# Three 3x3 convolutions as sixteen 32x32 products per tap, from images that stay on chip

**Profiler page.** How to read it: one execution, slowest core, us unless ns; L and a number is a source line. 1 busy time by engine, 2 the same in 40 slices (tenths; PEclk the granted TensorE clock), 3 DMA queues, 4 the chain that set the end, 5 groups by cost and what they waited for, 6 DMA issues and landing times.

```text
span 127.4 us, 2276 instructions
## 1 busy us (share of the span) xinstructions
PE 102.6 (80%) x884; PEld 47.3 (37%) x884; DVE 67.0 (53%) x162; ACT 36.7 (29%) x78; POOL 48.5 (38%) x53
## 2 busy tenths in 40 slices
PE   6820459999999999999999999998980699959800
PEld 2200128512543554645365454532230124523500
DVE  5479773711586594678864479675124001322372
ACT  4310240002403202222311312212242025974781
POOL 6299999000000000475089037409410000444860
PEclk9975555559999999999999999999999779985995
DMA  3999999995999993019827954996999194942426
GB/s 118 367 216 321 304 224 205 212 143 103 232 199 222 205 213 76 0 40 232 203 55 184 220 125 132 229 255 162 255 229 238 32 245 120 238 127 82 167 86 247
DMA packets 11507, 23.13 MB, mean 181 GB/s; under 512 B 4584, under 2 KB 5224, under 8 KB 11496
## 3 DMA queue, kind: packets, MB, share of 16 engines
q1 hardware_dynamic: 10600, 20.13, 65.4%
q0 software_dynamic: 896, 2.85, 9.4%
HBM read 13.32 MB, written 2.98 MB: 128 GB/s over the span
## 4 chain that ended last, share of the span: by engine, by line
PE 48%; DVE 18%; DMA 15%; SPq 8%; ACT 4%; issue 3%; POOL 1%; DVEq 0%; ACTq 0%
PE conv_ps L932 25%; DMA q_dram<-qpad 8%; SPq L333 7%; PE turn_ps L976 6%; DVE r_exp L597 6%; DMA rep<-q_dram 4%; PE sconv_ps L992 3%; PE gate_ps L1008 3%; DMA x<-in_x 3%; DVE r_wgt L610 2%; PE turn_ps L1015 2%; PE gate_ps L886 2%; PE turn_ps L886 2%; PE sconv_ps L886 2%; POOL ratio L309 1%
## 5 line engine op out<-in xcount | busy, mean ns | idle before, releaser
L932 PE MATMUL conv_ps<-rep,w_mat 128*32 128x512 f32 (+2 forms) x408 | 38.3, 508 | 6.7 <-DMA rep<-pad 4.8
L932 PE MATMUL conv_ps<-rep,mixed 128*32 128x512 f32 x192 | 26.5, 648 | 0.0
L327 POOL TENSOR_TENSOR pad<-conv,x 128x512 f32<-128x512 f32 x5 | 6.4, 1276 | 39.8 <-DVE conv L679 39.8
L932 PEld LDWEIGHTS conv_ps<-rep,w_mat 128*32 128x32 f16 (+1 forms) x408 | 12.7, 109 | 23.5 <-issue 11.1
L503 ACT ACTIVATE levels<-conv_ps,bn_bias,bn_scale 128x512 uint8<-128x512 f32 (+1 forms) x17 | 12.6, 750 | 25.1 <-PE conv_ps L932 24.1
L309 POOL TENSOR_SCALAR ratio<-levels,out_ratio 128x512 f32<-128x512 uint8 (+1 forms) x6 | 9.0, 1501 | 21.2 <-ACT levels L503 21.2
L411 POOL MEMSET rep<- 32x4624 f32 x4 | 15.7, 3972 | 0.1
L751 DVE CAST qpad<-levels 128x512 f16<-128x512 uint8 x8 | 3.9, 493 | 17.0 <-ACT levels L503 17.0
L665 DVE TENSOR_REDUCE stats<-turn_ps 128x16 f32<-128x512 f32 x16 | 10.3, 685 | 3.7 <-PE turn_ps L976 3.4
L761 DVE SCALAR_TENSOR_TENSOR total<-ratio,x 128x512 uint8<-128x512 f32 (+1 forms) x9 | 6.3, 703 | 9.3 <-POOL ratio L309 8.7
L1015 PE MATMUL turn_ps<-idle 128*128 128x512 f16 x24 | 10.1, 560 | 1.2 <-DVE idle L562 1.2
(11 more groups left out here) (119 smaller groups left out, 105.0 us busy)
## 6 DMA issues: line engine op xcount, KB each, us to landing
rep<-in_x_pad SPq DMA_DIRECT2D x9, 577.0 KB, 16.0
rep<-pad SPq DMA_DIRECT2D x36, 135.8 KB, 4.1
x<-in_x SPq DMA_DIRECT2D x4, 512.0 KB, 10.5
out<-conv SPq DMA_DIRECT2D x7, 256.0 KB, 2.1
rep<-q_dram SPq DMA_DIRECT2D x6, 288.5 KB, 4.9
rep<-pad POOLq DMA_DIRECT2D x12, 135.8 KB, 4.3
rep<-in_x_pad SPq DMA_DIRECT2D x3, 306.0 KB, 7.7
rep<-q_dram POOLq DMA_DIRECT2D x3, 288.5 KB, 4.6
```

Source lines behind the costliest of these rows:

```text
L932: mm = nc.tensor.matmul(conv_ps[n % 3][C * j:C * (j + 1), 0:n_rows * W], lhs, rows, start=(a == 0 and term == 0), stop=(a == 2 and term == ...
```

**Old kernel.**

| what | us |
|---|---|
| time, median of 2 runs | 137.66 (135.99 and 139.33) |
| time of the profiled execution | 129.23 |
| its span on the core | 127.4 |
| TensorE matmul busy | 102.6 |
| VectorE, ScalarE, GpSimd busy | 67.0, 36.7, 48.5 |
| mean granted TensorE clock, of full speed | 0.88 |

**Computes.**

```python
# first block: weights mixed per image out of 16 experts
p = mean(x, (2, 3)); h = relu(bn(p @ rw1.T)); g = sigmoid(bn(h @ rw2.T))
w = einsum('be,eoihw->boihw', softmax(g @ rw3.T + rb3), experts)
out = conv3x3_per_image(x, w)
out = out * sigmoid(bn(relu(bn(mean(out, (2, 3)) @ ca_w1.T)) @ ca_w2.T))    # per channel
sp = concat([mean(out, channel), max(out, channel)])
x = out * sigmoid(bn(conv7x7(sp, sa_w))) + x                                # per pixel
# second block: weights rounded to 8 bits, activations clipped and rounded to 255 steps
out = pact(bn(conv3x3(x, wquant(w1))), a1)
out = pact(bn(conv3x3(out, wquant(w2))), a2)
return pact(requant(out, a3 / 255) + requant(x, a3 / 255), a3)
```

**Modification.** No shifted copies are made, and q does not go through DRAM. Each tap of a 3x3 kernel is 16 products of 32 channels x 32 channels x (up to) 512 pixels, one on each 32x32 tile of TensorE; a shift is a view into the stored image, cut at the border. The images are taken in two units of eight. Layout A (`xa`, `qa`) has one whole image per 32 partitions, layout B (`conv`, `y`, `xb`) half an image; each convolution reads one and leaves the other in four PSUM banks (`conv_ps[row]`). Between the stages all four banks are emptied, by ScalarE and VectorE in turn. x is loaded twice, once per layout, and the halves of y exchange a border row by DMA. The mixed weights of a unit come from 24 products into one tile and are copied by ScalarE and VectorE, nine taps wide. The order of the stages is first (unit 0, 1), second (0, 1), third (0, 1). The weights and experts are arranged on the host.

```diff
-        rep = sb("rep", [P, G, J, PADPIX])
-        conv_ps = [pb(f"conv_ps{i}", [P, HALF]) for i in range(3)]
...
+        xa = sb("xa", [P, G, PIX])
+        xb = sb("xb", [P, UNITS, Q, HALF])
+        y = sb("y", [P, UNITS, Q, YROWS * W])
+        qa = sb("qa", [P, G, PIX], F16)
+        conv_ps = [pb(f"conv_ps{i}", [P, HALF]) for i in range(Q)]
...
-            def copies_of_x(g, done, first=0, end=SPAN):
-        def copy_of_y(queue, g, k, j):
-        def q_to_dram(queue, g):
-        def copies_of_q(queue, g):
-                        nc.gpsimd.memset(image16(LAST, j)[0:3 * C, 0:PADW:PADW - 1, :], 0.0).then_inc(copy_zero, 1)
-                nc.gpsimd.memset(rep[3 * C:P, g, :, :], 0.0).then_inc(zero_rep, 1)
...
+            load_group(0)
+            sp.dma_start(params_sb[:, :], params).then_inc(par_in, 16)
+            load_group(1)
+            sp.dma_start(ex[:, :, :].rearrange("p k f -> p (k f)"), experts).then_inc(ex_in, 16)
+            for g in range(2, G):
+                load_group(g)
+            for i in range(2):
+                for dst, src in ((w_raw, w_rows), (w_cols, w_turned)):
+                    four = bass.AP(src.tensor, i * C * C * TAPS, [[0, Q], [C * TAPS, C], [1, C * TAPS]])
+                    sp.dma_start(dst[:, i, :], four).then_inc(w_in, 16)
+            sp.dma_start(band[:, :, :, :].rearrange("p a u c -> p (a u c)"), band_rows).then_inc(band_in, 16)
+            for u in range(UNITS):
+                for s in range(2):
                     for h in range(2):
+                        sp.dma_start(xb[quad(2 * s + h), u, :, :], x_b[u, s, h]).then_inc(xb_in[u], 16)
+            for u in range(UNITS):
+                wait_y(sp, u)
+                if u == 0:
+                    sp.wait_ge(border_ok, 2)
+                for s in range(2):
+                    top, low = quad(2 * s), quad(2 * s + 1)
+                    sp.dma_start(y[top, u, :, W * (ROWS + 1):W * (ROWS + 2)], y[low, u, :, W:2 * W]).then_inc(halo_in[u], 16)
+                    sp.dma_start(y[low, u, :, 0:W], y[top, u, :, W * ROWS:W * (ROWS + 1)]).then_inc(halo_in[u], 16)
+            for u in range(UNITS):
+                for r in range(Q):
+                    sp.wait_ge(res_ok, Q * u + r + 1)
+                    for s in range(2):
+                        for h in range(2):
+                            sp.dma_start(out_b[u, s, h][:, r, :], conv[quad(2 * s + h), u, r, :]).then_inc(out_done, 16)
+            sp.wait_ge(out_done, 16 * UNITS * Q * 4)
...
+            def route_mixed(u):
+                act.wait_ge(mix_mm, u + 1)
+                for r in range(Q):
+                    src = turn_ps[quad(0), 0:3 * 256].rearrange("p (a k r f) -> p r a k f", a=3, k=OB, r=Q)[:, r]
+                    dst = mixed[quad(r), u, :, 0, :].rearrange("p a (k f) -> p a k f", k=OB)
+                    nc.scalar.activation(dst, src, ACT.Copy).then_inc(mixed_act, 1)
...
+            for u in range(UNITS):
+                sum_x(2 * u)
+                sum_x(2 * u + 1)
+                route_hidden(u)
+                route_gate(u)
+                route_softmax(u)
+                route_mixed(u)
+            for r in (0, 2):
+                empty_first(0, r)
+            chan_hidden(0)
+            chan_gate(0)
+            chan_scale(0)
+            for r in (0, 2):
+                empty_first(1, r)
+            spatial_gate(0)
+            chan_hidden(1)
+            chan_gate(1)
+            chan_scale(1)
+            spatial_gate(1)
+            act.wait_ge(bn_ok, 1)
+            for u in range(UNITS):
+                for i in (0, 2):
+                    quantise(1, u, i)
+            quantise(2, 0, 0)
+            quantise(2, 0, 2)
+            finish(0, 0)
+            finish(0, 1)
+            quantise(2, 1, 0)
+            quantise(2, 1, 2)
+            finish(0, 2)
+            finish(0, 3)
+            for r in range(Q):
+                finish(1, r)
...
+            def gates(u):
+                spatial_gate(u)
+                spatial_spread(u, 0)
+                spatial_spread(u, 1)
+                for r in range(Q):
+                    apply_gate(u, r)
+                    if r + 2 < Q:
+                        spatial_spread(u, r + 2)
+                    if not y_by_pool(r):
+                        add_x(u, r)
...
+            sum_x(1)
+            route_diag(0)
             route_gate(0)
             route_max(0)
             route_softmax(0)
             route_matrix(0)
             sum_x(2)
             sum_x(3)
             route_diag(1)
+            route_mixed(0)
             route_gate(1)
             route_max(1)
             route_softmax(1)
             route_matrix(1)
+            clip_constants()
             weight_rows()
+            weight_scales()
+            weight_integers(0)
+            weight_integers(1)
+            weight_terms()
+            bn_factor()
+            bn_constants()
+            band_mean()
+            route_mixed(1)
+            empty_first(0, 1)
+            empty_first(0, 3)
+            chan_gate(0)
+            for r in range(Q):
+                pixel_stats(0, r)
+            empty_first(1, 1)
+            empty_first(1, 3)
+            chan_gate(1)
+            gates(0)
+            for r in range(Q):
+                pixel_stats(1, r)
+            gates(1)
+            second_inputs(0)
+            second_inputs(1)
+            results(0)
+            results(1)
...
+            def first_product(u, tap, col, row, start, stop):
+                s, h = divmod(col, 2)
+                a, b = tap
+                top = 1 if (h, a) == (0, 0) else 0
+                low = ROWS - 1 if (h, a) == (1, 2) else ROWS
+                left, right = max(0, 1 - b), min(W, W + 1 - b)
+                src = xa[quad(row), 2 * u + s, :].rearrange("p (y x) -> p y x", x=W)
+                rows = ROWS * h + a - 1
+                dst = conv_ps[row][quad(col), :].rearrange("p (y x) -> p y x", x=W)[:, top:low, left:right]
+                return nc.tensor.matmul(dst, mixed[quad(row), u, a, b, s::2],
+                                        src[:, rows + top:rows + low, left + b - 1:right + b - 1], start=start, stop=stop)
...
+            def tap_products(kind, u, n):
+                tap = CENTRE if n == 0 else OTHERS[n - 1]
+                if n == 0 and kind == 0:
+                    pe.wait_ge(mixed_act, 4 * (u + 1))
+                    pe.wait_ge(mixed_dve, 8 * (u + 1))
+                if n == 0 and kind == 1:
+                    wait_y(pe, u)
+                    pe.wait_ge(w1_ok, 1)
+                if n == 3 and kind == 1:
+                    pe.wait_ge(halo_in[u], 16 * 4)
+                if n == 0 and kind == 2:
+                    pe.wait_ge(q_ok, Q * (u + 1))
+                    pe.wait_ge(w2_ok, 1)
+                if n == 0 and stage(kind, u):
+                    last, v = STAGES[stage(kind, u) - 1]
+                    for i in range(Q):
+                        pe.wait_ge(*emptied(last, v, i))
                 terms = 2 if kind == 2 else 1
                 for term in range(terms):
+                    for col in range(Q):
+                        for row in range(Q):
+                            start, stop = n == 0 and term == 0, n == TAPS - 1 and term == terms - 1
+                            if kind == 0:
+                                mm = first_product(u, tap, col, row, start, stop)
+                            elif kind == 1:
+                                mm = second_product(u, tap, col, row, start, stop)
+                            else:
+                                mm = third_product(u, tap, col, row, term, start, stop)
+                            if stop and col == Q - 1:
+                                mm.then_inc(conv_mm, 1)
...
+            early = conv_ps[0][:, :]
             pe.wait_ge(idle_ok, 1)
+            keep_warm(14, early)
             route_hidden(0)
+            keep_warm(1, early)
             route_gate(0)
+            keep_warm(2, early)
             route_logits(0)
+            keep_warm(4, early)
             route_spread(0)
+            keep_warm(1, early)
+            route_mix(0)
+            keep_warm(6, early)
+            for n in range(TAPS):
+                tap_products(0, 0, n)
+                if n == 1:
+                    route_hidden(1)
+                if n == 3:
+                    route_gate(1)
+                if n == 4:
+                    route_logits(1)
+                if n == 6:
+                    route_spread(1)
+            turn_scales()
+            route_mix(1)
+            for n in range(TAPS):
+                tap_products(0, 1, n)
+                if n == 1:
+                    chan_hidden(0)
+                if n == 2:
+                    chan_gate(0)
+                if n >= 5:
+                    turn_pixels(0, n - 5)
+            keep_warm(8, gate_ps[:, :])
+            spatial_conv(0)
+            chan_hidden(1)
+            chan_gate(1)
+            for r in range(Q):
```

(133 more changed lines are left out.)

940 lines of the change are left out of this document (263 added, 677 removed).

**After the run.** The kernel now needs 7.0% more time.

| | before | after |
|---|---|---|
| median time, us | 135.18 (10 runs, 133.54 to 139.33) | 145.61 (11 runs, 143.13 to 147.01) |
| time of the profiled execution | 129.23 | 145.92 |
| its span | 127.4 | 143.9 |

The change makes the kernel slower: the ratio is 1.070, interval 1.058 to 1.082. It is formed from the faster runs of each kernel alone; the medians give 1.077.

What follows compares the result with a forecast made beforehand. The prediction took TensorE to bound the kernel's middle and copying both sides. Start 18, first stage pair 27, gates 18, second pair 22, third pair 21 and tail 11 made 117 us, range 104 to 134.

Steps and rivals of the forecast that it cites:

- the first pair: First stage, units 0 and 1: a term of 27 us in the sum, after a start of 18 us.
- tiles that do not overlap: Sixteen-tile products: rows share issue at 60 ns or more a record, float32 taps 2 us, total 165 us; slower given 0.11.
- the tiles overlap: Convolutions: with tiles side by side a float32 tap takes 1.00 us, 36 to 40 us of work instead of 48.
- the stretch of copies: From 87 to 113 us, mostly copies of y and q with DMA waits of 4.73 and 5.50 us: claimed to go.
- GpSimd's clears go and give 9 us at the start: Before the first convolution: VectorE's 7.24 us addition and 2.71 us product shrink without the clears, saving about 9 us.
- give back 3: At the start: waiting for two x groups and the wider mix of expert weights cost 3 us of the saving.
- the wait for the mixed weights: New serial part: mixed weights wait behind VectorE's weight preparation, 5 us.
- The gates in series, 18 us: Between convolutions: eight statistics pairs of 1.3 us and eight spread-and-multiply rounds of about 1.7 us, some 18 us uncovered.
- Stage ends of 1.5 us each: Five stage ends where four banks are emptied before the next tap: 1.5 us each, 7 us.
- a second pair of 22 us: Second stage, both units: a term of 22 us in the sum.
- float16 taps are held at 31 ns a record: 36 float16 tap terms of sixteen records: held by 31 ns a record, 0.5 us each, 18 us, no gain.
- The end: Tail of the kernel: a serial part of 11 us.

**Why the prediction was wrong.**

It was forecast that the kernel would fall to 117 us; it rose to 145.6. The main cause: TensorE stands idle for 47.8 us instead of 24.8, because work that VectorE does in the order of its list, a single PSUM bank for the gates and the queue of the results now stand between and behind its stages, and it goes at half clock behind those pauses. This is shown by a kernel that leaves the sixteen-tile products as they are. In it VectorE copies the mixed weights of unit 0 before it waits for unit 1 and prepares the fixed weights under the first taps, the gates of unit 0 go to four banks, and idle products fill the pauses that are left. It took 127.6 us (125.9 to 129.3) beside 138.1 of the kernel before (129.5 to 140.8). With the results on two queues and the last two of unit 0 finished earlier as well, it took 123.2.

By parts of the profiled execution, the first stage started at 24.1 us instead of 18, the first pair took 38.9 us instead of 27, the gates 18.8 instead of 18, the second pair 26.8 instead of 22, the third pair 20.4 instead of 21 and the end 14.9 instead of 11. The one way to a slower kernel that the forecast described, tiles that do not overlap, is not how it became slower.

- **That the tiles overlap: right.** A float32 tap of sixteen tiles takes 1.06 us, as forecast (1.0 to 1.1), and the rival of 165 us from tiles that share their issue fell. All three convolutions take 58.1 us of TensorE instead of 64.8. The Trainium skill, TensorEngine Tiling (Array Packing), under Key Properties, says that different tiles run in parallel; the trace agrees.
- **That the stretch of copies, from 87 to 113 us, goes too: it went, but there was little to win.** TensorE had waited 6.8 us for copies in the whole run before, and in the stretch from 87 to 113.6 us it had been busy for 20.1 us of 26.6. The forecast took a chain that was mostly copies for time that would go.
- **That GpSimd's clears go and give 9 us at the start: right, but the step on what comes back, "give back 3", failed.** The addition of 7.24 us took 0.16 and the product of 2.71 us 0.27, 9.5 us less. Yet the first stage started at 24.07 us, not at 18 (24.53 before), so that some 9 us came back. The second x group arrived 3 us later. The 24 products of the wider mix took 4.1 us, at half clock, beside 3.7 before. The rest, some 5.5 us, is the copying behind them: VectorE, which could have copied the mixed weights at 17.7 us, first waited for ScalarE's sums of unit 1 until 20.5 and then copied for 3.0 us.
- **That the wait for the mixed weights costs 5 us: wrong, it was 12.5 us.** The forecast took the wait for a short one behind VectorE's weight preparation. But that preparation begins only when TensorE passes the last routing product of unit 1, at 34.1 us, so that nearly all of it lies after the taps. With that order changed the kernel took 138.7 us, 6.9 less, and this pause 5.5 us.
- **The clock: missing from the sum.** It priced every product at its time at full clock. The mean granted clock fell from 0.88 to 0.77 in the profiled executions (0.76 to 0.81 in the timed runs of the kernel after). Behind the 12.5 us pause the first two taps, 64 records, took 3.86 us, and 2.31 us with idle products in the pause; four gate products took 1.09 us instead of 0.63. With idle products added and no wait taken away the kernel took 136.5 us, 9.1 less, of which some 5 us lie in the stretches behind them. Of the 11.9 us by which the first pair was too low, 7.5 are the wait for the mixed weights and some 3.3 are the first two taps of each unit at half clock.
- **The gates in series, 18 us: the number was right, partly by luck.** They took 18.8 us with half clock in them, and 16.1 at full clock with four banks.
- **Stage ends of 1.5 us each, and a second pair of 22 us: too low.** The three that stand alone took 2.0 to 2.7 us. The second pair took 26.8 us, for the gates of unit 1 between its taps and the emptying of four banks, 2.7 us.
- **That float16 taps are held at 31 ns a record: wrong, and the time of the third stage was right by luck** (20.4 us, forecast 21). With the results on two queues, where this stage partly ran at full clock, 128 records took 1.64 us there, 12.8 ns each or 0.205 us for sixteen tiles; at half clock 83 took 1.97 us, 23.7 ns each. In the kernel after it is the clock that made them slow, and 2.4 us of pauses at "issue". The 31 ns were the time of 256 columns on four tiles: 48 products of 512 columns had taken 2.78 us before, 58 ns each, so it was no floor under a record.
- **The end: 14.9 us, not 11.** SyncE issued 32 DMAs of 64 KB, 24 of them after the last product at 0.46 us each. With the last two results of unit 0 finished earlier and half of the DMAs on GpSimd's queue the end took 10.5 us, beside 14.9 where only the rest of the kernel was changed. The Trainium skill, DMA: Bandwidth & Descriptors, section Issuing engines are not separate DMA queues, says that issuing from several engines saves only the issue time; the trace agrees in that the engines' work ended equally early, 6.4 us after the last product, in both.

What stays open: why the granted clock of the same code differs from kernel to kernel where nothing was changed near it, and what the pauses at "issue" are. The last part of the third stage ran at 0.60 in the kernel after and at 1.00 in two of the others. The 24 products of the first mix took 4.1 us in the kernel after and in two others, and 2.25 us in four; up to 1.9 us of a single gain can come from this.

**What to carry to other kernels.**

When a change replaces a fine pipeline (12 blocks over four groups) by a few large stages, count what stands between the stages before counting the products: for each engine in order, what it must finish, and what keeps it from beginning earlier. Price the products that come after a pause at half clock, or fill the pause. Before counting a stretch of copies as won, look at how long the engine that bounds the kernel waits in it. Look at how many DMAs one queue has to issue after the last product, and give large DMAs an outermost dimension that spreads over the engines.

**What the runs showed of the hardware.**

- A DMA from 64 partitions of 2 KB to DRAM, its DRAM side written as 2 x 32 x 512 elements, ran at a DMA share of 0.13 and 50 GB/s for 31 us. In the kernel after, with DMAs from 32 partitions and a DRAM side of 32 x 512, the whole end averaged 106 GB/s at a share of 0.41, bound by their issue.
- With VectorE's order changed, which took waits away from TensorE, it stopped at "issue" for 3.2 us in the first stage and for 5.1 us in the third (2.4 in the kernel after). The page counts 15 transfers on the instruction queue (0.25 MB) where the kernel before has 7 (0.11 MB), with 1926 records of products and as many of weight loads instead of 884. A transfer of that queue falls into the 3.2 us. That the pauses are waits for instructions is likely, but no run separates it.

The DMA part of the page of the kernel with VectorE's order changed, from 24.0 to 27.4 us:

```profile
q8 instruction: 1, 0.02, 2.4%
```

- VectorE's addition of 32x4 numbers took 7.24 us while GpSimd cleared `rep`, and one of 32x8 numbers 0.16 us without it. GpSimd's clears of 3.95 us each followed one another from 6.51 us, with new ones at 14.29 and 18.21; the addition ended at 14.37 and the product of 2.71 us at 18.34. A reciprocal of VectorE between the two, at 14.40, took 0.17 us, so not every instruction was held. The Trainium skill, SBUF — State Buffer, section SBUF: two separate sides, says that VectorE and GpSimd share a port pair by an exclusive lock that is held for a whole instruction, and for VectorE only in some kinds of instruction; the two traces agree with it.
